# A kernel of eight attention and FFN layers: first attention turned by an fp32 matmul with diagonals, value projections and preparations moved

**Profiler page.** The page is one execution under the profiler, slowest core; times in us unless marked ns, Lnnn a source line. Parts: engine busy times, 40 slices in busy tenths (PEclk is TensorE's granted clock), DMA queues, the critical chain, the costliest instruction groups (busy, mean ns, idle before and its releaser), DMA issues.

```text
span 586.5 us, 8899 instructions; the slowest of 8 cores (578.8 to 586.5 us)
## 1 busy us (share of the span) xinstructions
PE 454.3 (77%) x3241; PEld 306.2 (52%) x3241; DVE 375.7 (64%) x781; ACT 277.4 (47%) x573; POOL 243.2 (41%) x272
## 2 busy tenths in 40 slices
PE   2499579998867828457788884769898989957996
PEld 1254267885643313213344343346655858846985
DVE  2436368766787998458888883677832336325776
ACT  1346233643441022069888884636655256314441
POOL 2000154652320350017777773487764310032782
PEclk9999869999978975756656656879999999986999
DMA  8592000001930000689999997300043030000000
GB/s 228 154 355 72 0 1 1 1 2 37 336 131 2 0 0 0 213 304 170 172 184 158 179 171 118 143 1 1 0 173 133 2 150 13 2 0 0 1 2 20
DMA packets 74708, 53.20 MB, mean 91 GB/s; under 512 B 69829, under 2 KB 70901, under 8 KB 72616
## 3 DMA queue, kind: packets, MB, share of 16 engines
q1 hardware_dynamic: 74664, 52.63, 35.1%
HBM read 35.58 MB, written 0.26 MB: 61 GB/s over the span
## 4 chain that ended last, share of the span: by engine, by line
PE 42%; DVE 22%; POOL 16%; issue 10%; DMA 5%; ACT 3%; SPq 1%; POOLq 0%; DVEq 0%
POOL arena_b L1373 11%; PE ps L363 10%; DMA arena_c<-in_a_bv 3%; PE ps L2111 3%; PE ps L1269 3%; PE ps L1197 2%; PE ps L2119 2%; PE ps L2073 2%; DVE xn L168 2%; PE ps L629 2%; PE ps L1066 2%; POOL arena_c L151 1%; PE ps L1058 1%; DVE arena_a L971 1%; DVE arena_a L973 1%
## 5 line engine op out<-in xcount | busy, mean ns | idle before, releaser
L1422 DVE TENSOR_SCALAR_CACHE_REDUCE arena_a<-ps,arena_c 128x1024 bf16<-128x1024 f32 x64 | 84.1, 1314 | 13.9 <-PE ps L1508 9.1
L1471 ACT ACTIVATE arena_a<-ps,arena_c 128x1024 f32<-128x1024 f32 x64 | 76.5, 1195 | 1.2 <-DVE arena_a L1422 1.2
L363 PE MATMUL ps<-arena_c_r 128*128 128x256 f32 (+1 forms) x378 | 70.5, 330 | 0.9 <-DVE arena_c_r L536 0.9
L149 POOL TENSOR_SCALAR var_e<-bn_mv 128x2 f32<-128x2 f32 x8 | 1.5, 191 | 161.3 <-DVE bn_mv L161 161.3
L1508 PE MATMUL ps<-arena_c 128*128 128x512 bf16 x128 | 58.6, 579 | 10.5 <-ACT arena_a L1471 9.2
L363 PEld LDWEIGHTS ps<-arena_c_r 128*128 128x128 f32 x378 | 55.7, 208 | 6.2 <-DVE arena_c_r L536 1.1
L1373 POOL TENSOR_SCALAR arena_b<-arena_a,arena_c 128x1024 f16<-128x1024 f32 x32 | 35.8, 1119 | 3.1
L1373 POOL TENSOR_SCALAR arena_b<-arena_a 128x1024 f16<-128x1024 f32 x32 | 33.4, 1045 | 2.5
L1522 PEld LDWEIGHTS ps<-arena_c 128*128 128x128 f16 x512 | 29.5, 104 | 4.0 <-issue 3.9
L1520 PEld LDWEIGHTS ps<-arena_c 128*128 128x128 f16 x352 | 20.7, 104 | 19.6 <-DVE arena_c L1415 13.6
L1522 PE MATMUL ps<-arena_c 128*128 128x16 f16 x512 | 30.9, 173 | 0.0
(11 more groups left out here) (323 smaller groups left out, 1101.5 us busy)
## 6 DMA issues: line engine op xcount, KB each, us to landing
arena_a<-in_m_wa SPq DMA_DIRECT2D x1, 2176.0 KB, 9.2
arena_a<-in_m_wb SPq DMA_DIRECT2D x1, 2176.0 KB, 13.9
arena_b<-in_m_w SPq DMA_DIRECT2D x1, 2176.0 KB, 8.8
ctxT<-in_ctxT SPq DMA_DIRECT2D x1, 2048.0 KB, 11.5
arena_a<-in_m_wa SPq DMA_DIRECT2D x1, 2048.0 KB, 25.3
arena_a<-in_m_wb SPq DMA_DIRECT2D x1, 2048.0 KB, 31.3
arena_a<-in_m_w SPq DMA_DIRECT2D x1, 2048.0 KB, 34.3
arena_a<-in_ctx SPq DMA_DIRECT2D x1, 2048.0 KB, 9.8
```

The source lines that it names most:

```text
L363: m = nc.tensor.matmul(to, a, b, start=start and n == 0, stop=stop and n == 2, **kw)
L1422: nc.vector.tensor_scalar(scaled, score(i, half), nsq[:, j, h:h + 1], start, ALU.mult, ALU.min, accum_out=bias[:, i % 2, half:half + 1]).t ...
L1471: nc.scalar.activation(part(n, half, ex), score(n, half), ACT.Exp, scale=sq[:, j, h:h + 1], bias=bias[:, n % 2, half:half + 1], accum_out= ...
```

**Starting point.**

- median of 3 runs: 596.62 us (594.02 to 603.57)
- profiled execution: 588.24 us
- its span, slowest core (core 4): 586.5 us; the eight cores 578.8 to 586.5 us
- busy, share of the span: PE 77%, DVE 64%, ACT 47%, POOL 41%
- chain that ended last: PE 42%, DVE 22%, POOL 16%, issue 10%, DMA 5%
- first attention: first scores at 8.94 us, `x_res` added at 68.49 us
- first value projection: 26.62 us

**Reference program.**

```python
x = x + _L0_xattn_ref(_layernorm(x), ctx, ctx)     # the first attention
x = x + _L0_ffn_ref(_layernorm(x), ...)            # 8 experts, top 2
...
x = x + _L2_xattn_ref(_layernorm(x), ctx, ...)     # its keys and values depend on ctx alone
...
def _L0_xattn_ref(q, k, v):                        # 8 heads of 16 rows; softmax over 256 columns
    qh, kh, vh = (a.reshape(b * h, 16, 256) for a in (q, k, v))
    sm = softmax(einsum('bdm,bdn->bmn', qh, kh) * scale, axis=-1)
    return einsum('bmn,bcn->bcm', sm, vh).reshape(b, c, m)

def _L2_xattn_ref(x, cond, Wq, bq, Wkv, bkv, Wp, bp):
    kv = cond @ Wkv + bkv
    ...
```

**Patch.**

- The first attention scales and turns its weights in one step: POOL writes four 128x128 diagonals of the reciprocals for a unit, and PE multiplies with them (fp32) where it transposed with the identity. DVE no longer scales the weights.
- Weights and turned weights lie in another arena, the turned ones in 4 places. A product now takes two units whose rows are different quarters of the tile, so there are 4 products instead of 8.
- Value projections: the first follows the scores of unit 1; 5 stand in the loop, the sixth behind the last turn, and 2 in the FFN ahead of the transposes of the normalised `x_res`, in banks 6 and 3.
- The value weights, the context and the value bias become one load ahead of the other weights of the third attention. The small arrays and weights of the first FFN also come ahead of those.
- Bias preparation and the first three roundings of the first FFN run at the end of the attention (`ahead`). Zeroing two staging places moves from POOL's part of the FFN into the attention. POOL makes the first two rests before the statistics of the FFN, and the third after `xn`.
- ACT touches the exponential's table at the start.

The core of the diff:

```diff
-        ctxT_in = load(0, sem("ctxT_in"), (ctxT[:], d["ctxT"]), order=0.5)
...
+            UNITS_, PT = T * PER // 2, PER // 2
+            PLACES, TURNED_PLACES = 3, 4
+            take = carve(B, 2080, HALVES_AT)
             q = take([T, 2, D])
             kt, vt, vt_eo = take([T, D]), take([KB, TOK]), take([KB, 2, TOK])
-            prob, probT = take([PLACES, 4, D]), take([2, KB, D])
-            nmax, sums, rinv = take([PAIRS, 4]), take([PAIRS, 4]), take([PAIRS, 4])
+            nmax, sums, rinv = take([UNITS_, 4]), take([UNITS_, 4]), take([UNITS_, 4])
             even_odd, scale_eo = take([2]), take([2, T])
+            wide = carve(C, 0, 8192)
+            prob, probT = wide([PLACES, 4, D]), wide([TURNED_PLACES, 2, KB, D])
+            diag = wide([2, 4, P])
...
+            VALUES_FROM = 1
...
+                for i in range(UNITS_ + TURN):
+                    if i < UNITS_:
                         eng.wait_ge(sc_made, i + 1)
                         s = SC + 2 * (i % 2)
                         nc.vector.tensor_reduce(nmax[:, i, :], ps[:, s:s + 2, :].rearrange("p b (m n) -> p (b m) n", n=D),
                                                 axis=AX.X, op=ALU.max, negate=True).then_inc(mx, 1)
+                    if 0 <= i - 1 < UNITS_:
+                        eng.wait_ge(ex, i)
+                        nc.vector.reciprocal(rinv[:, i - 1, :], sums[:, i - 1, :]).then_inc(rec, 1)
                     n = i - TURN
-                    if 0 <= n < PAIRS:
-                        eng.wait_ge(tr, n + 1)
-                        after(eng, pv, n)
-                        nc.vector.tensor_copy(probT[:, 0, :, :].rearrange("p a b -> p (a b)"), ps[:, TR, :]).then_inc(cp_v, 1)
-                    if i < PAIRS:
-                        eng.wait_ge(ex, i + 1)
-                        vs.mark(nc.vector.reciprocal(rinv[:, i, :], sums[:, i, :]))
-                        vs.wait()
-                        for r in range(4):
-                            to = prob[:, i % PLACES, r, :]
-                            last = nc.vector.tensor_scalar(to, to, rinv[:, i, r:r + 1], None, ALU.mult)
-                        last.then_inc(nm, 1)
-                eng.wait_ge(pv, PAIRS)
+                    if n >= 0:
+                        eng.wait_ge(tr_v, n + 1)
+                        after(eng, pv, n // 2 - 1)
+                        nc.vector.tensor_copy(probT[:, n % TURNED_PLACES, 0, :, :].rearrange("p a b -> p (a b)"),
+                                              ps[:, TR, :]).then_inc(cp_v, 1)
+                    if i == UNITS_:
+                        ahead["m0_biases"](vs)
+                eng.wait_ge(pv, UNITS_ // 2)
                 nc.vector.tensor_tensor(x_res[:], x_res[:], ps[:, PV, :].rearrange("p (t c) -> p t c", t=T), ALU.add).then_inc(x_done, 1)
...
+                for i in range(UNITS_):
+                    if i in (3, 5):
+                        keys_zero((i - 3) // 2)
+                    eng.wait_ge(rec, i + 1)
+                    after(eng, tr_a, i - 1)
+                    for r in range(4):
+                        last = nc.gpsimd.tensor_scalar(diag[:, i % 2, r, :], ident[:], rinv[:, i, r:r + 1], 1.0, ALU.mult, ALU.mult)
+                    last.then_inc(nm, 1)
 
             def scalar(ss):
                 eng = ss.eng
-                for i in range(PAIRS + TURN):
-                    if i < PAIRS:
+                nc.scalar.activation(table_in, neg_half[:, 0:4], ACT.Exp)
+                for i in range(UNITS_ + TURN):
+                    n = i - TURN
+                    if n >= 0:
+                        eng.wait_ge(tr_a, n + 1)
+                        after(eng, pv, n // 2 - 1)
+                        nc.scalar.activation(probT[:, n % TURNED_PLACES, 1, :, :].rearrange("p a b -> p (a b)"), ps[:, TR + 1, :],
+                                             ACT.Copy).then_inc(cp_a, 1)
+                    if i < UNITS_:
                         eng.wait_ge(mx, i + 1)
-                        after(eng, tr, i - PLACES + 1)
+                        after(eng, tr_a, i - PLACES + 1)
                         for r in range(4):
                             last = nc.scalar.activation(prob[:, i % PLACES, r, :],
                                                         ps[:, SC + 2 * (i % 2) + r // KB, r % KB * D:(r % KB + 1) * D], ACT.Exp,
                                                         bias=nmax[:, i, r:r + 1], accum_out=sums[:, i, r:r + 1])
                         last.then_inc(ex, 1)
-                    n = i - TURN
-                    if n >= 0:
-                        eng.wait_ge(tr, n + 1)
-                        after(eng, pv, n)
-                        nc.scalar.activation(probT[:, 1, :, :].rearrange("p a b -> p (a b)"), ps[:, TR + 1, :], ACT.Copy).then_inc(cp_a, 1)
-                        values_scalar(ss, n)
+                    if VALUES_FROM < i <= VALUES_FROM + VALUES_IN_L0 - 1:
+                        values_scalar(ss, i - 1 - VALUES_FROM)
+                    if i == UNITS_:
+                        ahead["m0_round"](eng, 0)
+                        ahead["m0_round"](eng, 1)
+                ahead["m0_round"](eng, 2)
+                values_scalar(ss, VALUES_IN_L0 - 1)
...
-                    two, e = divmod(rest, 2)
+                    e, two = divmod(rest, 2)
...
                 def turn(i):
                     eng.wait_ge(nm, i + 1)
-                    after(eng, cp_v, i)
-                    after(eng, cp_a, i)
-                    for n in range(2):
+                    for n, (mine, copied, before) in enumerate(((tr_v, cp_v, i), (tr_a, cp_a, i))):
+                        after(eng, copied, before)
                         for nb in range(KB):
                             for mb in range(KB):
-                                m = nc.tensor.transpose(ps[:, TR + n, nb * D + mb * P:nb * D + (mb + 1) * P],
-                                                        prob[:, i % PLACES, n * KB + mb, nb * P:(nb + 1) * P], ident[:])
-                    m.then_inc(tr, 1)
-
-                def product(i):
-                    t, e, pairs = unit(i)
-                    if i == 0:
+                                m = nc.tensor.matmul(ps[:, TR + n, nb * D + mb * P:nb * D + (mb + 1) * P],
+                                                     prob[:, i % PLACES, n * KB + mb, nb * P:(nb + 1) * P],
+                                                     diag[:, i % 2, n * KB + mb, :], start=True, stop=True)
+                        m.then_inc(mine, 1)
+
+                def product(j):
+
+                    if j == 0:
                         eng.wait_ge(masked, 4)
-                    eng.wait_ge(cp_v, i + 1)
-                    eng.wait_ge(cp_a, i + 1)
+                    eng.wait_ge(cp_v, 2 * j + 2)
+                    eng.wait_ge(cp_a, 2 * j + 2)
                     for nb in range(KB):
-                        for n, rows in enumerate(pairs):
-                            m = nc.tensor.matmul(ps[rows, PV, t * D:(t + 1) * D], vt_eo[:, nb, e, t * P + rows.start:t * P + rows.stop], probT[:, n, nb, :],
-                                                 start=e == 0 and nb == 0, stop=e == 1 and nb == KB - 1)
+                        for i in (2 * j, 2 * j + 1):
+                            t, e, pairs = unit(i)
+                            for n, rows in enumerate(pairs):
+                                m = nc.tensor.matmul(ps[rows, PV, t * D:(t + 1) * D], vt_eo[:, nb, e, t * P + rows.start:t * P + rows.stop],
+                                                     probT[:, i % TURNED_PLACES, n, nb, :], start=e == 0 and nb == 0, stop=e == 1 and nb == KB - 1)
                     m.then_inc(pv, 1)
 
-                for i in range(PAIRS + PRODUCT):
-                    if i < PAIRS:
+                for i in range(UNITS_ + TURN + 1):
+                    if i == UNITS_ + TURN:
+                        values_tensor(VALUES_IN_L0 - 1)
+                    if i < UNITS_:
                         scores(i)
-                    if 0 <= i - TURN < PAIRS:
+                    if i % 2 == 0 and i >= 4:
+                        product((i - 4) // 2)
+                    if 0 <= i - TURN < UNITS_:
                         turn(i - TURN)
-                    if 0 <= i - TURN < PAIRS:
-                        values_tensor(i - TURN)
-                    if i >= PRODUCT:
-                        product(i - PRODUCT)
+                    if VALUES_FROM <= i < VALUES_FROM + VALUES_IN_L0 - 1:
+                        values_tensor(i - VALUES_FROM)
...
+            X_PARTS = 2 if biased else 1
+
+            def biases(vs):
+                vs.eng.wait_ge(*small_in)
+                vs.mark(nc.vector.tensor_scalar(ba_s, ba, act_scale, None, ALU.mult))
+                vs.mark(nc.vector.tensor_scalar(bb_1, bb, 1.0, None, ALU.add))
+                vs.mark(nc.vector.tensor_copy(b2_parts[:, 0, :], b2))
+                vs.wait()
```

(141 more changed lines are left out.)

**Effect.** Slower: a run takes 1.9% more time than it did.

The changed kernel takes 604.67 us (602.15 to 616.03, 4 runs) against 595.32 us (592.39 to 603.57, 4 runs) for the kernel before on the same chip. The ratio is 1.0186, with a 95% interval of 1.0134 to 1.0237: slower by 1.9%, some 11 us. Ratios are formed from undisturbed runs, medians from all.

A forecast was written before the change was run, and what follows sets the result against it. The first attention was taken as bound by a load wait, then by PE. Removing the wait gave 10 us, the body net 0, the FFN 4.5: about 15 us faster, 582 us, range 573 to 594.

The forecast's parts named there:

- The body of the first attention: First attention after the first value projection starts: work added and removed on PE about cancels, net 0.
- turns: First attention on PE: fp32 matmuls of two records replace transposes of one, so 10.4 us grows to perhaps 17, +7.
- products: First attention on PE: products pair up over four quarters of the columns, half of 8.5 us, -4.2.
- The third: First attention on PE: two of eight value projections leave it, 2.2 us each, so -4.5 us.
- The wait of the first projection for its load: Start of the first attention: with value weights, context and bias loaded earlier, the first value projection starts 10 us sooner.
- DVE's scaling: First attention: the scaling of the weights on DVE that leaves was off the path; no gain was counted for it.
- Bias preparation taken off the FFN's chain and a shorter `xn`: First FFN: bias preparation leaves the chain, -3 us, and xn runs without POOL beside it, -1.5 us.
- The two projections placed there: First FFN: two value projections moved there fill a gap that the normalisation leaves on PE.
- POOL's diagonals: First attention: they replace DVE scaling in a unit's chain, +1 to +2 us where late units have no projection as cover.
- The way to a slower kernel: First attention: diagonals and fp32 turn lengthen eight units by over 2 us each, FFN clock falls longer; 600 us, chance 0.06.

The follow-up runs named there:

- both edits: The changed kernel with ScalarE copying the value projection first and the turn a transpose with VectorE scaling; ratio 0.9858 to the kernel before.

**Why the prediction was wrong.**

The prediction was 582 us, 15 us faster; the kernel became 11 us slower by the ratio.

The main cause of the measured outcome is a wait that the change makes and that the prediction did not look for: PE may start the next value projection only when ScalarE has copied out the one before, since they share PSUM bank 6, and the new code puts that copy behind the next unit's exponentials. PE stands idle 12.4 us for it in the attention (3.1 us, four times), and the work behind each pause runs in part at the lower clock level, 1.2 GHz (a projection took 3.24 to 3.68 us, not 1.72). With the copy moved to the head of ScalarE's step, and nothing else changed, the kernel went from 1.0186 to 0.9863 of the time before, some 19 us, and the first attention ended at 57.3 us, not 80.3.

Step by step:

- The body of the first attention: work on PE moved about and was said to cancel, "Net 0." This is the step that failed. Two of its terms were right: turns +7.7 us (10.4 to 18.1, +7 was said), products -4.2 (8.5 to 4.3, as said). The third, -4.5 for two value projections that leave, did not come: the six that stayed took 19.4 us on the profiled core, more than the 17.9 of eight before, since four ran at the lower clock. The larger error was to take busy time for the length of the body. The sum counted what PE does and not in which order ScalarE lets it. By core medians the body, from the first projection to the residual, went from 39.7 to 63.0 us. With the copy moved it was 40.4, and the six projections took 12.2 us against 16.6 for eight before (core 0), so net 0 is about right for a kernel without the wait.
- The wait of the first projection for its load, 10 us to be gained. Mis-sized: it was read on core 4, where the value bias landed last, at 26.6 us (19.6 on the earliest core); the median first projection stood at 22.1 and came to 17.3. And little of those 5 us was on the chain: with the loads' order alone changed in the kernel before, the time was 0.9996 of it (0.9950 to 1.0042), because exponentials and DVE's scaling carry the first units anyway.
- Bias preparation taken off the FFN's chain and a shorter `xn`, 4.5 us. Right in mechanism and near in size: from the attention's residual to the FFN's, the kernel before took 72.8 us on six of eight cores and the changed one 67.5 to 67.6 on all, 5.2 us less. `xn` fell from 2.62 to 0.75 us. The two projections placed there cost nothing that shows.
- POOL's diagonals, "+1 to +2" at the late units. 1.53 us stand on the chain at the last unit. DVE's scaling was called off the path; the kernel before has it on its chain once in the body, 1.14 us. With the copy moved, going back to transposes and DVE changed the time from 0.9863 to 0.9858 of the kernel before, where either number is known to about 0.7%: the fp32 turn costs PE some 8 us of work and the kernel nothing that can be measured.
- The way to a slower kernel was put at 600 us, by longer turns and diagonals. The time was near that, the mechanism wasn't: with the turn taken back in the changed kernel the ratio stayed at 1.022. That the number came near is luck.

So the gain of the design is about 1.4% and not 2.5%, and the order of one copy turned it into a loss of 1.9%. By core medians the kernel with the copy moved is 4.5 us ahead at the end of the attention and 10.9 at the end of the first FFN. Neither the load's new order nor the fp32 turn could be shown to add to this. Why some 8 of the 11 us reach the end, and not all, isn't shown.

**What to carry to other kernels.**

Before summing durations, write down for each step which instruction empties the buffer that the next one needs, and what stands before it in its own engine's queue: a copy of 0.6 us behind another of 0.6 and 1.8 us of exponentials cost PE 3.1 us each time. A wait at the start that one core shows is to be read on all cores, and on the chain that would take its place. Where PE has to pause, give a second price, with the work behind the pause at the lower clock level: it came so on most cores, not on all.

**What the runs showed of the hardware.**

- Behind pauses of 3.1 us on PE, a projection of 1.72 us took 3.24 to 3.68 (changed kernel, core 1); over the attention the lower clock added some 9.6 us to 12.3 of idle time (core 0, the changed kernel against the one with the copy moved). But a core can come through: with the turn taken back, core 4 made the projection behind a pause of 3.1 us in 1.98 us at a granted clock of 1.00, while core 0 of the same execution took 3.78 at 0.50.
- Eight 128x128 turns cost 1.98 to 2.05 us as fp32 matmuls and 1.02 to 1.04 as transposes in dense work. The transposes follow the clock: eight took 1.02 us at a granted clock of 1.00 and 1.90 at 0.50 (core 0 with both edits).
- The same load of 1 KB, the value bias, landed between 19.6 and 26.6 us on the eight cores of one execution of the kernel before.
- Two of DVE's bias steps, a cast and a subtraction of 24x256, took 0.28 and 0.41 us when they began before POOL's subtractions of 128x512 (1.3 us each), and 1.26 and 1.38 us when they ran into them.
